# Gate rows read in two halves, the first group's router sooner, and VectorE's blocks in another order

## The edit

The edits are these:

- `send_gates`: each of the four reads is split in two, one for each half of 64 partitions; each adds 16 to its semaphore, so the waits count 32.
- `at_step(j, lag)` gives the step of a late part. For groups 0 and 1 it is 4j + lag as before; for group 2 the lags 7 to 15 come one step later, for group 3 the lags 8 to 15. Lags themselves change: Z 13 to 12, `x2` and both halves 14 to 13, `lg` and the logits 15 to 14. The router's second part (from the differences on) of groups 0 and 1 stays at 4j + 15; in groups 2 and 3 it follows the logits directly.
- VectorE's order within a step is now: gate multiplication, result, SR, bias shift (step 4), PG, low half, residual, Z, logits and router, GT's copy, variance, ON. The blocks become functions; the code in them is as before save for the variance.
- ScalarE's tanh stands ahead of the transposed outputs.
- GpSimd's roots: r1 r2 = ((1 + eps) v + eps^2)^-0.5 is computed first, from two operations; the other one, which only the logits need, after it. Eight operations become six.
- The variance: the division by 63 is taken into the constants of the inverse root, two operations become one.
- `shift_bias` is called for one expert pair at a time, in steps 1 to 4; VectorE takes the result at step 4.
- The bias and the first two of the six weight products stand behind the second transposition, not behind the fourth.
- Banks: `ss` of later groups in 6, `y` in 6, `e` in 4 and 5 in the other order, and `on` 0 ahead of `e`.

```diff
+def at_step(j, lag):
+    return 4 * j + lag + (1 if j >= 2 and (7 if j == 2 else 8) <= lag < 16 else 0)
@@ pe_steps
-        if t == 0:
-            s += [(("b1", r), 4 + r, 1) for r in range(2)]
+    if 1 <= t <= 4:
+        s += [(("b1", t - 1, r), 4 + r, 1 if t == 4 else 0) for r in range(2)]
-            + late(10, (("y",), 4)) + late(14, (("x2",), 6)) + late(15, (("lg",), 7))
-    s += late(5, (("ss",), 7))
+            + late(10, (("y",), 4)) + late(13, (("x2",), 6)) + late(14, (("lg",), 7))
+    s += late(5, (("ss",), 6))
+    s += late(9, (("on", 0), 6))
-        s.append((("e", u - 1), 5 - (u - 1) % 2, 1))
+        s.append((("e", u - 1), 4 + (u - 1) % 2, 1))
@@ send_gates
-                        sp.wait_ge(gates_in[ep], 16 * j)
-                    sp.dma_start(GB[:, j % 2, ep, :],
-                                 gates[j, ep].unsqueeze(1).to_broadcast([2, C, 512])).then_inc(gates_in[ep], 16)
+                        sp.wait_ge(gates_in[ep], 32 * j)
+                    for d in range(2):
+                        sp.dma_start(GB[C * d:C * d + C, j % 2, ep, :],
+                                     gates[j, ep, d].partition_broadcast(C)).then_inc(gates_in[ep], 16)
@@ GpSimd, token roots
-                    step(G.tensor_scalar(work, v, EPS_T, None, ALU.add))
-                    step(G.tensor_tensor(r1, work, NHALF[:, 0:4], ALU.pow))
-                    step(G.tensor_tensor(work, r1, r1, ALU.mult))
-                    step(G.tensor_tensor(work, work, v, ALU.mult))
-                    step(G.tensor_scalar(work, work, EPS_T, None, ALU.add))
-                    step(G.tensor_tensor(r2, work, NHALF[:, 0:4], ALU.pow))
-                    G.tensor_tensor(r1, r1, r2, ALU.mult).then_inc(rz_ready, 1)
-                    G.tensor_tensor(work, work, r2, ALU.mult).then_inc(rz_ready, 1)
+                    step(G.tensor_scalar(work, v, 1.0 + EPS_T, EPS_T * EPS_T, ALU.mult, ALU.add))
+                    G.tensor_tensor(r12, work, NHALF[:, 0:4], ALU.pow).then_inc(rz_ready, 1)
+                    step(G.tensor_tensor(work, work, r12, ALU.mult))
+                    step(G.tensor_scalar(r1, v, EPS_T, None, ALU.add))
+                    step(G.tensor_tensor(r1, r1, NHALF[:, 0:4], ALU.pow))
+                    G.tensor_tensor(work, work, r1, ALU.mult).then_inc(rz_ready, 1)
@@ weight products
-            weight_bias(0, 6)
-            end(weight_products(0, 6), "wt")
+                if j == 1:
+                    weight_bias(0, 6)
+                    weight_products(0, 2)
+            end(weight_products(2, 6), "wt")
@@ VectorE, variance
-                    step(V_.tensor_scalar(flat(VB), flat(VB), 0.0, 1.0 / (WT - 1), ALU.max, ALU.mult))
-                    step(V_.tensor_scalar(flat(VB), flat(VB), EPS_S, None, ALU.add))
+                    step(V_.tensor_scalar(flat(VB), flat(VB), 0.0, EPS_S * (WT - 1), ALU.max, ALU.add))
@@ VectorE, the order of a step behind gate, result, SR and the bias shift
+                for j in range(NG):
+                    if t == 4 * j + LAG:
+                        gate_pair(j)
+                for j in range(NG):
+                    if t == at_step(j, 13):
+                        low_half(j)
+                    if t == at_step(j, 11):
+                        residual(j)
+                    if t == at_step(j, 12):
+                        tokens_normalised(j)
+                for j in range(NG):
+                    if t == at_step(j, 14):
+                        logits(j)
+                        if j >= 2:
+                            router(j)
+                    if j < 2 and t == 4 * j + 15:
+                        router(j)
+                for j in range(NG):
+                    if t == 4 * j + LAG:
+                        gates_turned(j)
+                score_variance(t)
+                for j in range(NG):
+                    if t == at_step(j, 8):
+                        scaled_outputs(j)
```

More of the change, by code:

```diff
@@ L440, in _ @@
                                 ALU.add).then_inc(hop_added, 1)
-            for t in range(NPAIR + 8):
+            for t in range(NPAIR + 9):
                 if t < NPAIR and t % 2:
@@ L474, in end, with shift_bias @@
                 ins.then_inc(bank_filled[at_fill[use][0]], 1)
[L476 to L488, removed]
+            def shift_bias(e, r):
+                rows = slice(C * r, C * r + C)
+                if e == 0:
+                    begin("b1", 0, r)
+                for c in range(2):
+                    m = nc.tensor.matmul(PS[4 + r][:, 2 * e + c:2 * e + c + 1],
+                                         W1E[rows, e * HID + c * P:e * HID + c * P + P],
+                                         LNB[rows, 4 * r + e:4 * r + e + 1], start=True, stop=True)
+                if e == 3:
+                    end(m, "b1", 3, r)
             def weights():
@@ new lines, in gate @@
+            def gate(u):
+                j, ep = divmod(u, 4)
+                if ep == 0 and j >= 2:
+                    dve.wait_ge(*filled("out", j - 2))
+                dve.wait_ge(gates_in[ep], 32 * (j + 1))
+                dve.wait_ge(*filled("e", u))
+                if u >= 2:
+                    dve.wait_ge(gate_done, u - 1 - (u - 1) // 4)
+                b = 4 + u % 2
+                dst = AC[j % 2] if ep == 0 else GM
+                V_.scalar_tensor_tensor(out=dst[:, :], in0=PS[b][:, :], scalar=B2[:, ep:ep + 1],
+                                        in1=GB[:, j % 2, ep, :], op0=ALU.add, op1=ALU.mult).then_inc(bank_drained[b], 1)
+                if ep and u < 4 * NG - 1:
+                    dve.wait_ge(*drained("e", u))
+                    V_.tensor_tensor(AC[j % 2][:, :], AC[j % 2][:, :], GM[:, :], ALU.add).then_inc(gate_done, 1)
@@ new lines, in scaled_outputs @@
+            def scaled_outputs(j):
+                q0 = (4 * j) % 8
+                if j >= 1:
+                    dve.wait_ge(*filled("on", j - 1, 0))
+                    dve.wait_ge(*filled("on", j - 1, 1))
+                for q in range(4):
+                    V_.tensor_tensor(ON[:, q, :, :, :].rearrange("p w h d -> p h w d"),
+                                     OR[:, q0 + q, :, :, 0:HD],
+                                     RSC[:, q, :, :].unsqueeze(3).to_broadcast([P, 4, 2, HD]),
+                                     ALU.mult).then_inc(on_ready, 1)
@@ new lines, in residual, with tokens_normalised @@
+            def residual(j):
+                x1 = XR[:, 4 * j:4 * j + 4, :]
+                dve.wait_ge(*filled("y", j))
+                b = before[("y", j)][0]
+                V_.tensor_tensor(x1, PS[b][:, 0:256].rearrange("p (q c) -> p q c", q=4), x1,
+                                 ALU.add).then_inc(bank_drained[b], 1)
+                dve.wait_ge(*drained("y", j))
+                moments(x1, j).then_inc(mv_ready, 1)
+            def tokens_normalised(j):
+                dve.wait_ge(rz_ready, 2 * j + 1)
+                if j >= 1:
+                    dve.wait_ge(*filled("x2", j - 1))
+                for q in range(4):
+                    n_ = 4 * j + q
+                    last = V_.scalar_tensor_tensor(out=Z2[:, q, :, :], in0=twice(XR[:, n_, :]), scalar=MV[:, n_, 0:1],
+                                                   in1=RZ[:, 0, j, q:q + 1].unsqueeze(2).to_broadcast([P, 2, C]),
+                                                   op0=ALU.subtract, op1=ALU.mult)
+                last.then_inc(z2_ready, 1)
@@ new lines, in low_half, with result @@
+            def low_half(j):
+                dve.wait_ge(x2hi_ready, j + 1)
+                lo = X2[C:P, 512 * j:512 * j + 512]
+                b = before[("x2", j)][0]
+                V_.tensor_tensor(lo, PS[b][C:P, :], lo.bitcast(F32), ALU.subtract).then_inc(bank_drained[b], 1)
+            def result(j):
+                y = XR[:, 4 * j:4 * j + 4, :]
+                dve.wait_ge(*filled("out", j))
+                b = before[("out", j)][0]
+                parts = PS[b][:, :].rearrange("p (q d c) -> p q d c", q=4, d=2)
+                step(V_.tensor_tensor(y, parts[:, :, 0, :], y, ALU.add))
+                V_.tensor_tensor(y, parts[:, :, 1, :], y, ALU.add).then_inc(bank_drained[b], 1)
@@ L1141, in _ @@
+            for t in range(LAG + 4 * NG + 6):
                 u = t - LAG - 2
                 if 0 <= u < 4 * NG:
[L1144 to L1166, removed]
+                    gate(u)
@@ L1184, in _ @@
[L1184 to L1193, removed]
@@ L1194, in _ @@
-                j, r = divmod(t - 11, 4)
-                if r == 0 and 0 <= j < NG:
-                    x1 = XR[:, 4 * j:4 * j + 4, :]
-                    dve.wait_ge(*filled("y", j))
-                    b = before[("y", j)][0]
-                    V_.tensor_tensor(x1, PS[b][:, 0:256].rearrange("p (q c) -> p q c", q=4), x1,
-                                     ALU.add).then_inc(bank_drained[b], 1)
-                    dve.wait_ge(*drained("y", j))
-                    moments(x1, j).then_inc(mv_ready, 1)
```

175 lines of the change are left out of this document (79 added, 96 removed).

## The program it belongs to

```python
x = x + conv(_ln_c(x))                 # windowed mixing, 8 heads of 32
  # score = bias + q_n.pat_n + q.k + k_m.pat_m   per window and head, 64 x 64
  # score = (score - mean) / sqrt(var(ddof=1) + 1e-5);  out = score @ v;  out @ W_fin + b_fin
t = tokens(x)
z = _ln_t(t)                           # (t - m) / sqrt(v + 1e-5), of each token
t = t + ffn(z)
  # logits = z @ Wr + br; softmax over 8 experts; the two largest, rescaled to a sum of 1
  # xn = (z - mean) * rsqrt(var(z) + 1e-5); per expert: gelu((xn*g+b) @ W1 + b1) @ W2 + b2
  # out = sum of weight * expert output over the two chosen
```

## Baseline

| | |
|---|---|
| median of three runs | 213.57 us (213.45 to 214.53) |
| profiled execution | 212.58 us, span 210.9 us |
| PE busy | 164.8 us (78%) |
| PE weight loads | 98.2 us (47%) |
| DVE busy | 118.8 us (56%) |
| ACT busy | 101.6 us (48%) |
| POOL busy | 49.6 us (24%) |
| mean granted clock of PE | 0.921 |

### Profiler output for the unedited kernel

One profiled execution on the slowest core, in us unless ns is written; L12 is line 12 of the kernel. 1 busy time (PEld: TensorE's weight loads), 2 busy tenths in 40 slices (PEclk: granted clock), 3 DMA queues, 4 the chain that ended last, 5 costly groups with the idle time before them and its releaser, 6 DMA issues.

```text
span 210.9 us, 4268 instructions
## 1 busy us (share of the span) xinstructions
PE 164.8 (78%) x1584; PEld 98.2 (47%) x1584; DVE 118.8 (56%) x340; ACT 101.6 (48%) x201; POOL 49.6 (24%) x94
## 2 busy tenths in 40 slices
PE   7979899998899796981499963988969297993622
PEld 7856323358776565660055630546434253550111
DVE  3675778868824859778801589514953249302223
ACT  0556767774439866543066422554545055462000
POOL 6818453007531132713400024000410000000000
PEclk9999999999969999999569999999999879999555
DMA  6987995970000000000001110011210111111110
GB/s 156 216 217 194 306 317 166 413 307 2 3 0 3 3 3 0 3 5 0 3 34 49 47 52 21 20 45 52 74 44 37 47 71 49 35 47 50 71 48 25
DMA packets 11299, 17.05 MB, mean 81 GB/s; under 512 B 1992, under 2 KB 7760, under 8 KB 11152
## 3 DMA queue, kind: packets, MB, share of 16 engines
q1 hardware_dynamic: 10672, 16.51, 23.9%
q10 hardware_dynamic: 608, 0.28, 0.5%
HBM read 12.00 MB, written 4.78 MB: 80 GB/s over the span
## 4 chain that ended last, share of the span: by engine, by line
DMA 32%; DVE 26%; PE 26%; issue 7%; SPq 6%; ACT 2%; POOL 0%; POOLq 0%; DVEq 0%
DMA GB<-gates 22%; DMA SCN<-moved 5%; DMA gates<-GT 3%; PE PS L514 3%; DVE SCN L1105 3%; PE PS L675 3%; PE PS L611 3%; SPq L354 2%; DVE GM L1153 2%; PE PS L558 2%; SPq L336 2%; DMA moved<-TMG 2%; SPq L341 1%; PE PS L686 1%; DVE ON L1190 1%
## 5 line engine op out<-in xcount | busy, mean ns | idle before, releaser
L955 ACT ACTIVATE HR<-PS,B1P 128x512 f32<-128x512 f32 x64 | 39.4, 690 | 26.5 <-PE PS L698 26.5
L709 PE MATMUL PS<-HR,W2s 128*64 128x512 f32 x128 | 32.8, 636 | 4.0 <-DVE GM L1153 3.4
L697 PE MATMUL PS<-X,W1H 128*128 128x512 f32 x64 | 28.4, 443 | 0.0
L698 PE MATMUL PS<-X,W1L 128*128 128x512 f32 x64 | 26.7, 418 | 0.0
L1153 DVE SCALAR_TENSOR_TENSOR GM<-PS,B,GB 128x512 f32<-128x512 f32 x12 | 9.0, 749 | 18.8 <-DMA GB<-gates 18.8
L1153 DVE SCALAR_TENSOR_TENSOR AC<-PS,B,GB 128x512 f32<-128x512 f32 x4 | 3.0, 751 | 26.7 <-DMA GB<-gates 21.0
L709 PEld LDWEIGHTS PS<-HR,W2s 128*64 128x64 f32 x128 | 8.1, 143 | 20.4 <-issue 14.8
L932 ACT ACTIVATE BV<-PS 64x256 f32<-64x256 f32 x32 | 12.3, 383 | 7.9 <-PE PS L595 7.5
L1172 DVE TENSOR_TENSOR SR<-PS,SCN 128x512 f32<-128x512 f32 x16 | 10.5, 684 | 9.0 <-PE PS L611 8.6
L697 PEld LDWEIGHTS PS<-X,W1H 128*128 128x128 f32 x64 | 13.2, 206 | 5.0 <-issue 2.5
L698 PEld LDWEIGHTS PS<-X,W1L 128*128 128x128 f32 x64 | 13.2, 206 | 2.4
(11 more groups left out here) (142 smaller groups left out, 295.6 us busy)
## 6 DMA issues: line engine op xcount, KB each, us to landing
moved<-TMG SPq DMA_DIRECT2D x16, 256.0 KB, 3.1
SCN<-moved SPq DMA_DIRECT2D x8, 512.0 KB, 6.9
GB<-gates SPq DMA_DIRECT2D x16, 256.0 KB
W1R<-in_W SPq DMA_DIRECT2D x2, 512.0 KB, 7.1
W1E<-in_W SPq DMA_DIRECT2D x2, 256.0 KB, 5.5
W2s<-in_W SPq DMA_DIRECT2D x1, 512.0 KB, 4.7
out<-XR SPq DMA_DIRECT2D x4, 128.0 KB, 14.6
REL<-in_rel SPq DMA_DIRECT2D x2, 225.0 KB, 5.2
```

The lines of the kernel that those rows point to most:

```text
L697: nc.tensor.matmul(ps[:, :], W1H[:, col:col + P], X2[:, j * 512:j * 512 + 512], start=True, stop=False)
L698: end(nc.tensor.matmul(ps[:, :], W1L[:, col:col + P], X2[:, j * 512:j * 512 + 512], start=False, stop=True), "h", n)
L709: m = nc.tensor.matmul(ps[d * C:d * C + C, :], W2s[:, 2 * (2 * ep + d) + c, :], HR[(4 * u + 2 * c + d) % 8][:, :], start=(c == 0), stop=(c ...
L955: A(HR[n % 8][:, :], PS[b][:, :], ACT.Gelu, bias=B1P[:, col:col + 1]).then_inc(bank_drained[b], 1)
```

## Forecast, written ahead of the run

Gate reads on two of sixteen DMA engines were taken to bound the chain's end. First gates at 98.9, three step groups and the tail reach 182.8; with start gain and seams 182.6, executed 184.3, median 185.3 us; range 181 to 192.

## On the chip

The kernel now needs 12.2% less time.

The changed kernel takes 188.2 us (median of 4 runs, 186.8 to 193.8) against 213.7 us: a ratio of 0.878 (0.872 to 0.883), 26 us less. Beside the experiments it took 187.9 us once more. 185.3 had been predicted. Its profiled execution (193.75 us, span 192.0) is one of the slower ones, in which TensorE's clock was low from 57 to 71 us; where a number depends on that, a quieter execution is named beside it.

What follows compares the result with a forecast made beforehand.

Steps and rivals of the forecast that it cites:

- The reads: Gate reads in halves: sixteen engines instead of two, 0.33 us per half, first row block after 3.0 us instead of 7.5.
- The first gates: Router of group 0 sooner: TensorE turns gates until 98.9, not 103.6; GT copied at 100.0, not 104.0.
- Steps 17 to 20: First group of expert steps: 28.3 us before, 22.6 predicted, with stalls and slow clock removed and 1.0 added.
- 2.6 us of slow clock go: In steps 17 to 20: TensorE's clock stays up after the shorter idle before the first gates, saving 2.6 us.
- Steps 21 to 24 and 25 to 28: Next two groups of expert steps: 23.3 us to 21.7 and 24.3 us to 19.7, as stalls and slow clock go.
- The tail: From 179.5 to 210.9 before: gates now copied at 163.9, last gate multiplication at 177.6, end at 182.8.
- What is late next: After the change: TensorE, with 4 us of stalls left before the gates' transpositions, and VectorE, some 80% busy.
- The bias shift: 32 tiny products spread as four pieces of 0.5 us over steps 1 to 4: from +1 to -1.5 us, 0 taken.
- The roots: GpSimd's first root after two operations, not seven; Z waits no longer; 0.8 us of VectorE saved, already in the times.
- Contention with GpSimd: VectorE's router or variance stretched beside GpSimd's root: 0 to 1.0 us for each group, 0 taken.
- Rival 2: Halves not spread: two engines still, a group's reads take 21 us as before; 207 us, chance 0.07.

Runs made afterwards that it cites:

- h2_outer_two: Changed kernel with each half read from a source of shape [2, 32, 512] in place of [64, 512]: 219.8 us, ratio 1.033.
- y1_banks: Changed kernel with `ss` of group 3 and `y` of group 2 in PSUM bank 7, not 6: 186.2 us, ratio 0.882.
- b0_shift_step0: Changed kernel with the bias shift in one piece at step 0, taken by VectorE at step 1: 187.9 us, ratio 0.879.
- b12_shift_step12: Changed kernel with the bias shift in one piece at step 12, behind the weighted values of pair 11: 186.2 us, ratio 0.871.

## Review

### Why the prediction was right, and where it was off

- **The reads** were read rightly: two engines before, at least 14 of the sixteen after. The Trainium skill, DMA: Bandwidth & Descriptors, section on why a DMA increments its semaphore by 16, has the rule, and h2_outer_two shows it from the other side: only that dimension was changed, and the share fell from 0.69 to 0.13. Three sizes were off. I took 0.5 us for an issue and 3.0 us to the first block; measured are 0.6 and, from 175.37 to 179.57, 4.2. A whole group lands in some 8 us, not 6, and the share stays under the forecast "near 1"; it cost little, since only the first multiplication of a group waits.
- **The first gates.** GT was to be copied at 100.0. The send is at 100.56 in y1_banks and 101.46 in b0_shift_step0, at 104.3 in the changed kernel's profile, where the long half clock stretches the way from score 0 to score 6 to 17.3 us (12.8 in y1_banks). So the place was right and the time 0.6 to 1.5 us early; the idle before it is 1.8 us (2 predicted), not 7.8.
- **Steps 17 to 20** are the term that failed: 22.6 predicted, 27.2 measured. Two steps of the working were wrong. "I add 1.0 for the variance and ON that now lie here" counted VectorE's time and not the banks. `ss` and `y` had moved from bank 7 to bank 6; I listed the change of banks under the change and costed it at nothing. Bank 6 is drained by GT's copy, now behind Z, and by the variance, now behind the router, so two reordered VectorE blocks hold TensorE for 1.03 and 2.16 us. And "2.6 us of slow clock go" took it that the clock stays up once the 7.8 us are gone; it fell behind both new waits, for 3.4 us each time. With the banks back (y1_banks) neither happens, and the group takes 22.8.
- **Steps 21 to 24 and 25 to 28**: 21.7 and 19.7 predicted, 22.7 and 19.8 measured from send to send. The stalls before the gates stay at 2.2 and 1.8 us as forecast.
- **The tail**: from GT's copy to the end of the span 18.9 predicted, 18.3 measured (173.7 to 192.0). "What is late next" had VectorE some 80% busy; it is 60% of the span.
- **The bias shift**: 0 taken within +1 to -1.5; the run at step 0 agrees. Not foreseen: it can be hidden in a wait of step 12, and the clock did not fall in the four profiles with it there.
- **The roots** were called covered ("Z waits no longer", in the sum at nothing of its own). They carry 3.3 us in the new order, since Z stands one step behind the residual. The sum was right because they were in the edit; the weight given to them was not.
- **Contention with GpSimd**: 0 taken, and the router's operations keep their 0.42 us. The variance's first operation is still stretched once, beside a square. The Trainium skill, GPSIMD Engine Reference, Specifications, would have it wider for operations with two SBUF inputs; this trace does not show that.
- **Rival 2** was priced 207 us; the runs that come nearest to it measure 212.6 (whole reads) and 219.8 (halves on two engines). The gain of an earlier start was no gain: with reads at 21 us a group, the group before still holds VectorE.

That the total came within 2.6 to 2.9 us is in part luck, since the term for steps 17 to 20 alone was 4.6 too small. Other terms were too large. In b12_shift_step12, which differs only in the shift and whose profiled execution took 185.9 us, steps 17 to 20 are 4.9 us and steps 21 to 24 0.7 us above the forecast, but the first gates leave 2.0 us before it, steps 25 to 28 take 1.4 us less and the tail 0.8 us less. How the terms add up in the changed kernel's median stays open: both profiles of it are of executions of 194 to 195 us, with the long half clock.

### What to carry to other kernels

When a transfer is slow, divide the DMA share by one sixteenth before anything else: 0.13 is two engines, and the cure was in the shape of the access pattern, not in its size. When blocks of an engine with a fixed order are moved, list for each PSUM bank who drains it and what now stands ahead of that block; here that list would have shown the two new waits, and the clock behind them cost as much again. And small work without a deadline is best put where the matmul engine waits anyway.

### What the runs showed of the hardware

- Two reads of 128 KB on two engines take longer by the pair than one of 256 KB: 5.97 (h2_outer_two) against 5.3 us. On the wide shape two halves are paced by their issues, 0.6 us each, with 2.7 to 3.6 us from an issue to landing.
- TensorE's granted clock fell to half rate (1.2 GHz) for 3.4 us behind each of the waits of 1.03 and 2.16 us on bank 6, which cost 3.4 us of TensorE's busy time (24.1 us in the changed kernel, 20.7 in y1_banks).
- With the bias shift in steps 0 to 4 the clock was at half rate for some 2 to 16 us around the first steps, in nine of ten profiles, beginning between 0.2 us ahead of the shift's first product and 3.3 us behind it; with it at step 12, in none of four. What causes it is not shown.
